# CoPE attention: the inclusive place sum first, anchors turned from the rounded places, and the lift ahead of the eighth relu term

## The chip, the cores and the metric

The kernel runs on 8 cores of one Trainium2 chip. Two cores share each of the four batches; both compute all of its attention and each returns 512 of its 1024 rows. No data passes between cores. The metric is the time of the slowest core for one execution, in microseconds of the device.

The engines are PE (TensorE), DVE (VectorE), ACT (ScalarE), POOL (GpSimd) and SP (SyncE), which here only issues DMAs. Each runs its own list of instructions in order, and semaphores order them between engines.

## The reference

One decoder layer: self attention, cross attention with contextual position encoding (CoPE), then a routed feed-forward. The change is in CoPE, for each of 16 heads:

```python
logits = jnp.einsum('bhqd,bhkd->bhqk', Q, K) / jnp.sqrt(jnp.asarray(d, Q.dtype))
gates = jax.nn.sigmoid(attn_logits)
pos = jnp.flip(jnp.cumsum(jnp.flip(gates, axis=-1), axis=-1), axis=-1)
pos = jnp.minimum(pos, npos_max - 1)
...
logits_int = jnp.einsum('bhqd,dn->bhqn', query, pos_emb)
logits_ceil = jnp.take_along_axis(logits_int, pos_ceil, axis=-1)
logits_floor = jnp.take_along_axis(logits_int, pos_floor, axis=-1)
w = pos - pos_floor
return logits_ceil * w + logits_floor * (1.0 - w)
scores = jax.nn.softmax(logits + cope(Q, logits, pos_emb), axis=-1)
```

A place is a running sum of gates over the keys, for each query; the position table is read at it by linear interpolation.

## The kernel before

The CoPE part works through 32 quads: a quad is one head and 512 queries, as four tiles of 128 queries. The keys are laid out as 128 partitions by 8 slots, so that each partition holds 8 neighbouring keys. A partition's 8 places lie close together, so one table position, the anchor (a multiple of 8), serves all of them: a one-hot matmul (`pick`) fetches 14 numbers around the anchor, and relu terms of the distance to the anchor (`BENDS`, eight of them) times the picked numbers give the interpolated value.

The program is a pipeline of tiles. While tile t of quad i is worked on, the places of quad i+1 are made:

- t = 0 and 1: PE makes four gate logits each (`gates`), ACT takes their tanh (`gate`) into the slots of `place`, then adds one to the four slots (`lift`), between the relu terms of the next tile (`past`; the last of them, on 1024 elements, is the eighth term). POOL adds slots up along a chain of six additions of 128x512 (`link`, `CHAIN`), three ahead of the adds of tile 1 and three ahead of the adds of tile 2. The fourth link writes slot 4, the sixth writes slot 7.
- t = 2: PE makes the place of slot 4 (`places`): slot 7, the partition's whole, summed over the partitions before it (the triangular tile `c_before`), plus slot 4 summed over the partitions up to and including this one (`c_upto`). DVE clamps it and rounds it (`near`) by adding 1.5 * 2^26, which leaves a multiple of 8, and subtracts that number again into `anchor`, with the columns reordered; `near_rest` makes the offset to the anchor and writes slot 4 anew.
- t = 3: PE transposes the anchors (`turn_anchor`), ACT casts them to bytes (`keep_anchor`, `c_anchorrows`), SP writes them to DRAM (`send_digits`, `t_digits`) and reads them back, each row repeated over 16 partitions (`load_hot`, `c_digits`), and DVE compares them with each partition's own number (`compare`, `c_hot`). The compared tile is what the `pick` of the next quad's first tile needs. POOL spreads the offset over the other slots (`spread`), half of the queries here and half at t = 0.

POOL also adds the seven products of each tile (`gather_up`). The order on each engine is written by hand in the `step` functions; nothing else schedules. PE's `pick(n + 1)` waits for `s_hot`, `places` waits for `s_chain`, and DVE's `compare` waits for the DMA. SP's queue has, one after the other, `load_table`, `send_digits`, two `load_hot`, `send_tables`, `load_v`.

Of the kernel before, what the change touches and what calls it, by code (L numbers as in the profile page):

```python
# [17 lines left out]
ALU = mybir.AluOpType  # L18
ACT = mybir.ActivationFunctionType
# [19 lines left out]
QT = 128  # L39
QUAD = 4 * QT  # L40
# [3 lines left out]
EIGHTS = 1.5 * 2.0 ** 26  # L44
# [7 lines left out]
BENDS = [(0, 4, 0, -4.0, -1.0, 7), (0, 3, 4, -6.0, -1.0, 6), (0, 2, 7, -8.0, -1.0, 5), (0, 1, 9, -10.0, -1.0, 4),  # L52
         (5, 3, 10, 0.0, 1.0, 9), (6, 2, 13, -2.0, 1.0, 10), (7, 1, 15, -4.0, 1.0, 11),
         (0, 8, 16, 2.0, 1.0, 8)]
# [853 lines left out]
def build_cope_attention(nc, q_parts, k_parts, v_heads, pos_emb, digit_rows, table_rows, reach, ident_dram):  # L908
# [7 lines left out]
    with ExitStack() as ctx:  # L916
        sb, ps, sem, sems = allocators(nc, ctx)
        ident = sb("c_ident", [128, 128])
        ident_r, neg_ident = sb("c_identr", [128, 128], F32R), sb("c_negident", [128, 128], F32R)
        before, upto = sb("c_before", [128, 128]), sb("c_upto", [128, 128])  # L920
# [2 lines left out]
        knots_whole, knots = sb("c_knotswhole", [128, 16, 16]), sb("c_knots", [128, 16, 16], F32R)  # L923
        whole_of = knots_whole[:, :, :].rearrange("p a m -> p m a")
        digit_row, digit = sb("c_digitrow", [1, 128]), sb("c_digit", [128, 1])
        thresholds = sb("c_thresholds", [128, len(BENDS)])
        q = [sb(f"c_q{r}", [128, QUAD], F32R) for r in range(3)]
        k = [sb(f"c_k{r}", [128, SEQ], F32R) for r in range(2)]
        v = [sb(f"c_v{s}", [128, 8, D_HEAD + 1]) for s in range(2)]
        place = [sb(f"c_place{s}", [128, 8, QUAD]) for s in range(2)]  # L930
        over = [sb(f"c_over{x}", [128, 24, QT]) for x in range(2)]
        rounded, anchor = sb("c_rounded", [128, QUAD]), sb("c_anchor", [128, QUAD])
        upper = [sb(f"c_upper{s}", [128, QUAD]) for s in range(2)]
        anchor_rows = sb("c_anchorrows", [128, QUAD], U8)
        digits = [sb(f"c_digits{x}", [128, 16, 128], U8) for x in range(2)]
# [2 lines left out]
        hot = [sb(f"c_hot{x}", [128, 16, 128]) for x in range(2)]  # L938
# [20 lines left out]
            sem(f"c_s{n}") for n in ("tableps", "gateps", "placeps", "anchorps", "pickps", "early", "scored", "logit", "peakps", "shifted", "pv"))  # L959
        s_tablesb, s_gate, s_lift, s_anchorsb, s_over, s_exp, s_norm = (  # L960
            sem(f"c_s{n}") for n in ("tablesb", "gate", "lift", "anchorsb", "over", "exp", "norm"))
        s_edge, s_anchor, s_near, s_hot, s_muxed, s_starthigh, s_start, s_prod, s_peak, s_rowmax, s_rden = (
            sem(f"c_s{n}") for n in ("edge", "anchor", "near", "hot", "muxed", "starthigh", "start", "prod", "peak", "rowmax", "rden"))
        s_chain, s_placed, s_add, s_merged, s_held = (sem(f"c_s{n}") for n in ("chain", "placed", "add", "merged", "held"))

        block = open_block(nc, ctx, sems)
# [13 lines left out]
        def after(eng, s, count):  # L980

            if count > 0:
                eng.wait_ge(s, count)
# [19 lines left out]
        def _(sp):  # L1003
# [38 lines left out]
            def send_digits(i, s):  # L1042

                sp.wait_ge(s_anchorsb, i + 1)
                sp.dma_start(digit_rows[s].rearrange("t p j -> p t j"), anchor_rows[:, :].rearrange("p (t j) -> p t j", t=4))\
                    .then_inc(s_digitrows, 16)

            def load_hot(i, s, t):

                x = t % 2  # L1050
                after(sp, s_hot, 4 * i + t - 1)
                if t == 0:
                    sp.sem_inc(s_hotfree, 1)
                    sp.wait_ge(s_digitrows, 16 * (i + 1))
                src = digit_rows[s, t].rearrange("(l h) j -> l (h j)", l=8).unsqueeze(1).to_broadcast([8, 16, 2048])
                sp.dma_start(digits[x][:, :, :], src).then_inc(s_hotload[x], 16)

# [34 lines left out]
        def _(pe):  # L1092
# [32 lines left out]
            def places(i, s, kept=None):  # L1125

                pe.wait_ge(s_gate, 8 * i + 8)
                if kept is not None:
                    pe.wait_ge(s_tablesb, kept)
                pe.wait_ge(s_chain, LINKS * (i + 1))  # L1130
                nc.tensor.matmul(gate_ps[:, :], before[:, :], place[s][:, 7, :], start=True, stop=False)
                nc.tensor.matmul(gate_ps[:, :], upto[:, :], place[s][:, 4, :], start=False, stop=True).then_inc(s_placeps, 1)

            def turn_anchor(i):

                pe.wait_ge(s_anchor, i + 1)
                pe.wait_ge(s_edge, 4 * i + 8)
                for t in range(4):
                    mm = nc.tensor.transpose(gate_ps[:, t * QT:(t + 1) * QT], anchor[:, t * QT:(t + 1) * QT], ident[:, :])
                mm.then_inc(s_anchorps, 1)  # L1140

            def pick(n, between):
# [124 lines left out]
        def _(act):  # L1267
# [8 lines left out]
            def gate(i, s, n):  # L1276

                act.wait_ge(s_gateps, 8 * i + n + 1)
                nc.scalar.activation(place[s][:, GATE_SLOT[n], :], gate_ps[:, :], ACT.Tanh, scale=0.5).then_inc(s_gate, 1)  # L1279

            def lift(i, s, n):

                act.wait_ge(s_gate, 8 * i + 4 * n + 4)
                a = place[s][:, 4 * n:4 * n + 4, :]
                nc.scalar.activation(a, a, ACT.Identity, bias=ones[:, 0:1]).then_inc(s_lift, 1)  # L1285

            def keep_anchor(i):

                act.wait_ge(s_anchorps, i + 1)
                after(act, s_digitrows, 16 * i)  # L1290
                nc.scalar.activation(anchor_rows[:, :], gate_ps[:, :], ACT.Copy).then_inc(s_anchorsb, 1)

            def past(n, which):

                i, s, t, x = where(n)
                act.wait_ge(s_placed, 4 * i + 2 * (t // 2) + 2)
                after(act, s_add, ADDS * (n - 1))
                if MIDDLE in which:
                    after(act, s_early, n - 1)
                for k in which:  # L1300
                    key, keys, at, _, sign, _ = BENDS[k]
                    nc.scalar.activation(over[x][:, at:at + keys, :], place[s][:, key:key + keys, t * QT:(t + 1) * QT], ACT.Relu,  # L1302
                                         scale=sign, bias=thresholds[:, k:k + 1]).then_inc(s_over, 1)
# [17 lines left out]
            def step(n):  # L1321
                i, s, t, x = where(n)
                more, most = i + 1 < QUADS, i + 2 < QUADS
                if live(n - 4):
                    norm(n - 4)
                if t == 3 and more:
                    keep_anchor(i + 1)
                if live(n - 2):
                    expo(n - 2)
                if t < 2 and more:  # L1330
                    for at in range(4):
                        gate(i + 1, 1 - s, 4 * t + at)
                        past(n + 1, PAST_AT[at])
                if t > 1 and most:
                    keep_table(i + 2, t - 2)
                if live(n + 1) and not (t < 2 and more):
                    past(n + 1, range(MIDDLE))
                    past(n + 1, (MIDDLE,))
                if t < 2 and more:
                    lift(i + 1, 1 - s, t)  # L1340

            for n in range(2):
                keep_table(0, n)
# [14 lines left out]
        def _(dve):  # L1358
            nc.vector.memset(ones[:, :], 1.0).then_inc(s_init, 1)
            nc.vector.memset(knots_whole[:, :, :], 0.0).then_inc(s_init, 1)  # L1360
            for k, (_, _, _, knot, _, _) in enumerate(BENDS):
                ins = nc.vector.memset(thresholds[:, k:k + 1], knot)
            ins.then_inc(s_init, 1)
            dve.wait_ge(s_const, 32)
            nc.vector.tensor_copy(ident_r[:, :], ident[:, :])
            nc.vector.tensor_scalar(neg_ident[:, :], ident[:, :], -1.0, None, ALU.mult).then_inc(s_init, 1)
# [8 lines left out]
            for m in range(2):  # L1375
                at = 10 + 2 * m
# [19 lines left out]
            def near(i):  # L1396

                dve.wait_ge(s_placeps, i + 1)
                nc.vector.tensor_scalar(gate_ps[:, :], gate_ps[:, :], 2.0 * NPOS + 6.0, -4.0, ALU.min, ALU.add).then_inc(s_edge, 1)
                dve.wait_ge(s_edge, 4 * i + 6)  # L1400
                after(dve, s_anchorps, i)
                nc.vector.tensor_scalar(rounded[:, :], gate_ps[:, :], 2.0 * NPOS - 6.0, EIGHTS, ALU.min, ALU.add).then_inc(s_edge, 1)
                dve.wait_ge(s_edge, 4 * i + 7)
                nc.vector.tensor_scalar(anchor[:, :].rearrange("p (t l h) -> p t h l", t=4, l=8),
                                        rounded[:, :].rearrange("p (t h l) -> p t h l", t=4, l=8), EIGHTS, None, ALU.subtract).then_inc(s_anchor, 1)

            def near_rest(i, s):

                dve.wait_ge(s_anchor, i + 1)
                nc.vector.scalar_tensor_tensor(out=rounded[:, :], in0=rounded[:, :], scalar=EIGHTS, in1=gate_ps[:, :],  # L1410
                                               op0=ALU.subtract, op1=ALU.subtract).then_inc(s_edge, 1)
                dve.wait_ge(s_edge, 4 * i + 8)
                nc.vector.tensor_scalar(upper[s][:, :], rounded[:, :], 0.0, None, ALU.is_le).then_inc(s_edge, 1)
                dve.wait_ge(s_edge, 4 * i + 9)
                nc.vector.scalar_tensor_tensor(out=place[s][:, 4, :], in0=upper[s][:, :], scalar=-4.0, in1=rounded[:, :],  # L1415
                                               op0=ALU.mult, op1=ALU.subtract).then_inc(s_near, 1)

            def compare(n, x, count):
# [638 lines left out]
```

## Time and profile before

| | us |
|---|---|
| median of 3 runs | 2620.83 |
| the runs | 2615.91 to 2662.01 |
| the profiled execution | 2621.11 |
| its span, slowest core (core 1) | 2619.4 |
| spans of the 8 cores | 2605.1 to 2619.4 |
| mean granted clock of TensorE, all cores | 0.924 to 0.928 |

The span runs from the first to the last instruction of a core; the execution adds 1.7 us to it. Busy times count an engine's own work, so an engine that waits for another shows a lower share. The granted clock is 1.00 at 2.4 GHz and 0.50 at 1.2 GHz. CoPE fills the span from about 760 us to about 2440 us.

### The profile page before, as it was taken

How to read it: one execution, taken by the hardware profiler on the slowest of the kernel's cores; microseconds unless marked ns; L12 is line 12 of the kernel's file. 1: busy time of each engine (PE TensorE's matmuls, PEld its weight loads, DVE VectorE, ACT ScalarE, POOL GpSimd, SP SyncE). 2: the span in 40 equal slices, each digit the busy share in tenths (PEclk: the TensorE clock that was granted, in tenths of full speed). 3: DMA queues.
4: the chain of work that ended last, by engine and by line, in shares of the span. 5: the costliest groups of instructions: out<-in, count | busy, mean ns of one | idle time of the engine just before them, and what ended most of it. 6: DMA issues, size and time to landing. Idle time of an engine off the chain costs nothing. (4 is left out here: it accounts for less than half of the span.)

```text
span 2619.4 us, 35737 instructions; the slowest of 8 cores (2605.1 to 2619.4 us)
## 1 busy us (share of the span) xinstructions
PE 2305.0 (88%) x12144; PEld 1648.0 (63%) x12144; DVE 1803.8 (69%) x3146; ACT 1206.6 (46%) x2046; POOL 1505.8 (57%) x1323
## 2 busy tenths in 40 slices
PE   7785999996935999999999999999999999999864
PEld 3563545553623777777777777777777777777621
DVE  2334444552434888888888888888888888888544
ACT  0241333332124566556655665665566556655210
POOL 0002334320014788878878887888788788878322
PEclk9896999998967999999999999999999999999876
DMA  7432121112412232222322222322223222222051
GB/s 194 97 88 89 56 58 50 56 43 63 117 48 51 47 70 50 48 63 57 55 48 62 60 51 44 74 50 50 62 56 57 48 61 62 51 44 54 3 151 60
DMA packets 491651, 166.98 MB, mean 64 GB/s; under 512 B 417730, under 2 KB 447170, under 8 KB 491470
## 3 DMA queue, kind: packets, MB, share of 16 engines
q1 hardware_dynamic: 473038, 162.60, 26.8%
q10 hardware_dynamic: 18432, 2.11, 0.5%
q8 instruction: 97, 1.59, 0.3%
q14 instruction: 84, 0.69, 0.1%
HBM read 117.14 MB, written 47.45 MB: 63 GB/s over the span
## 5 line engine op out<-in xcount | busy, mean ns | idle before, releaser
L1552 POOL TENSOR_TENSOR c_total<-c_total,c_over 128x384 f32<-128x384 f32 (+3 forms) x896 | 830.3, 927 | 179.1 <-DVE c_over L1455 67.4
L1302 ACT ACTIVATE c_over<-c_place,c_thresholds 128x384 f32<-128x384 f32 (+4 forms) x1024 | 553.5, 607 | 192.0 <-PE c_scoreps L1182 170.7
L1155 PEld LDWEIGHTS c_pickps<-c_table,c_hot 128*128 128x128 f32 x4096 | 490.1, 194 | 113.3 <-issue 67.6
L1155 PE MATMUL c_pickps<-c_table,c_hot 128*128 128x112 f32 x4096 | 497.8, 277 | 40.5 <-DVE c_hot L1421 19.9
L1542 POOL TENSOR_TENSOR c_place<-c_place 128x1024 f32<-128x1024 f32 (+1 forms) x128 | 267.7, 2112 | 150.3 <-DVE c_place L1415 150.3
L1455 DVE TENSOR_TENSOR c_over<-c_over,c_pickps 128x384 f32<-128x384 f32 (+3 forms) x896 | 341.5, 453 | 0.0
L1532 POOL TENSOR_TENSOR c_place<-c_place 128x512 f32<-128x512 f32 x192 | 245.5, 1279 | 49.7 <-ACT c_place L1285 31.0
L1430 DVE COPY_PREDICATED c_pickps<-c_upper,c_pickps 128x256 f32<-128x256 uint32 (+1 forms) x256 | 199.8, 826 | 93.0 <-PE c_pickps L1155 93.0
L694 POOL CAST a_q<-a_q 128x1024 fp32r<-128x1024 f32 x15 | 15.6, 1042 | 430.9 <-DMA a_k<-t_ka 397.6
L676 ACT ACTIVATE a_probs<-a_turnedps 128x1024 f32<-128x1024 f32 x128 | 131.1, 1024 | 283.6 <-PE a_turnedps L570 283.6
L1217 PEld LDWEIGHTS c_softps<-c_v,c_probs 128*128 128x128 f32 x2048 | 248.7, 193 | 9.8 <-issue 1.4
L1217 PE MATMUL c_softps<-c_v,c_probs 128*128 128x33 f32 x2048 | 241.9, 273 | 0.7 <-ACT c_o L1317 0.7
L1182 PE MATMUL c_scoreps<-c_over,c_ident 128*128 128x512 f32 x512 | 241.4, 594 | 0.0
L621 DVE TENSOR_REDUCE a_max<-a_peakps 128x1 f32<-128x1024 f32 x128 | 153.6, 1222 | 119.7 <-PE a_peakps L557 119.2
L1469 DVE TENSOR_REDUCE c_peak<-c_scoreps 128x128 f32<-128x1024 f32 x128 | 156.4, 1222 | 72.6 <-PE c_scoreps L1191 66.2
L1279 ACT ACTIVATE c_place<-c_gateps 128x512 f32<-128x512 f32 x256 | 151.7, 592 | 77.2 <-PE c_gateps L1122 77.2
L1421 DVE TENSOR_SCALAR c_hot<-c_digits,c_digit 128x2048 f32<-128x2048 uint8 x128 | 177.2, 1385 | 13.3 <-DMA c_digits<-t_digits 13.2
L1191 PE MATMUL c_scoreps<-c_total,c_ident 128*128 128x512 f32 x384 | 185.6, 592 | 0.0
L1174 PE MATMUL c_scoreps<-c_start,c_identr 128*128 128x512 f32 x512 | 167.1, 450 | 0.0
L1453 DVE TENSOR_TENSOR c_over<-c_over,c_pickps 128x512 f32<-128x512 f32 x256 | 163.7, 682 | 0.0
L1310 ACT ACTIVATE c_probs<-c_scoreps 128x1024 f32<-128x1024 f32 x128 | 130.9, 1023 | 66.8 <-PE c_scoreps L1204 66.8
L1445 DVE TENSOR_TENSOR c_total<-c_place,c_pickps 128x1024 f32<-128x1024 f32 x128 | 154.9, 1210 | 0.0
(213 smaller groups left out, 3344.0 us busy)
## 6 DMA issues: line engine op xcount, KB each, us to landing
c_digits<-t_digits SPq DMA_DIRECT2D x128, 256.0 KB
t_tables<-c_tablesb SPq DMA_DIRECT2D x64, 256.0 KB, 4.2
c_table<-t_tables SPq DMA_DIRECT2D x256, 56.0 KB, 6.2
a_q<-t_qa SPq DMA_DIRECT2D x16, 512.0 KB
a_k<-t_ka SPq DMA_DIRECT2D x16, 512.0 KB
c_q<-t_qb SPq DMA_DIRECT2D x64, 128.0 KB
c_k<-t_kb SPq DMA_DIRECT2D x32, 256.0 KB
t_kb<-m_out SPq DMA_DIRECT2D x16, 256.0 KB, 3.8
```

The costliest lines, as they stand in the source:

```text
L1155: mm = nc.tensor.matmul(pick_ps[:, h // 4, r * 8:(r + 1) * 8, 0:WIDTH], hot[t % 2][:, h, :], table[s][:, t * 16 + h, :, :], start=True, st ...
L1174: nc.tensor.matmul(score_ps[:, 4 * half:4 * half + 4, :], ident_r[:, :], start_at[x][:, part, :].unsqueeze(1).to_broadcast([128, 4, QT]), ...
L1182: mm = nc.tensor.matmul(score_ps[:, 4 * half:4 * half + 4, :], ident[:, :], over[x][:, 16 + 4 * half:20 + 4 * half, :], start=False, stop= ...
L1191: mm = nc.tensor.matmul(score_ps[:, 4 * half:4 * half + 4, :], ident[:, :], total[x][:, 4 * half:4 * half + 4, :], start=False, stop=True)
L1217: mm = nc.tensor.matmul(soft_ps[:, 256:256 + D_HEAD + 1], probs[x][:, key, :], v[s][:, key, :], start=(key == 0), stop=(key == 7))
L1302: nc.scalar.activation(over[x][:, at:at + keys, :], place[s][:, key:key + keys, t * QT:(t + 1) * QT], ACT.Relu, scale=sign, bias=threshold ...
L1421: nc.vector.tensor_scalar(hot[x][:, :, :], digits[x][:, :, :], digit[:, :], None, ALU.is_equal).then_inc(s_hot, 1)
L1430: ins = nc.vector.copy_predicated(pick_ps[:, :, :, at:at + width], far.unsqueeze(3).to_broadcast([128, 4, 32, width]), pick_ps[:, :, :, at ...
L1455: nc.vector.tensor_tensor(a, a, picked(col, keys), ALU.mult).then_inc(s_prod, 1)
L1532: nc.gpsimd.tensor_tensor(place[s][:, slot, :], place[s][:, slot, :], place[s][:, prev, :], ALU.add).then_inc(s_chain, 1)
L1542: nc.gpsimd.tensor_tensor(a, place[s][:, 4:5, cols].to_broadcast([128, keys, 256]), a, op).then_inc(s_placed, 1)
L1552: nc.gpsimd.tensor_tensor(a, a, b, ALU.add).then_inc(s_add, 1)
```

## The change

Four edits, all in CoPE:

1. `places` runs the inclusive sum (`c_upto` on slot 4) first, after the fourth link, and the exclusive sum (`c_before` on slot 7) second, after the sixth. Both accumulate into the same PSUM tile.
2. DVE no longer makes `anchor`. PE transposes `rounded` itself, ACT subtracts the rounding constant while casting (a bias of `-EIGHTS`), and the offset goes to a tile of its own.
3. The reordering of the columns, which the DVE pass did, is done by the write to DRAM, which becomes four DMAs, one for each tile of 128 queries.
4. `lift` runs ahead of the eighth relu term instead of after it.

```diff
-                sp.dma_start(digit_rows[s].rearrange("t p j -> p t j"), anchor_rows[:, :].rearrange("p (t j) -> p t j", t=4))\
-                    .then_inc(s_digitrows, 16)
+                for t in range(4):
+                    sp.dma_start(digit_rows[s, t].rearrange("(l h) j -> h l j", l=8), anchor_rows[:, t * 128:(t + 1) * 128])\
+                        .then_inc(s_digitrows, 16)
...
-                    sp.wait_ge(s_digitrows, 16 * (i + 1))
+                    sp.wait_ge(s_digitrows, 64 * (i + 1))
...
+                pe.wait_ge(s_chain, LINKS * i + 4)
+                nc.tensor.matmul(gate_ps[:, :], upto[:, :], place[s][:, 4, :], start=True, stop=False)
                 pe.wait_ge(s_chain, LINKS * (i + 1))
-                nc.tensor.matmul(gate_ps[:, :], before[:, :], place[s][:, 7, :], start=True, stop=False)
-                nc.tensor.matmul(gate_ps[:, :], upto[:, :], place[s][:, 4, :], start=False, stop=True).then_inc(s_placeps, 1)
+                nc.tensor.matmul(gate_ps[:, :], before[:, :], place[s][:, 7, :], start=False, stop=True).then_inc(s_placeps, 1)
...
-                pe.wait_ge(s_anchor, i + 1)
                 pe.wait_ge(s_edge, 4 * i + 8)
                 for t in range(4):
-                    mm = nc.tensor.transpose(gate_ps[:, t * QT:(t + 1) * QT], anchor[:, t * QT:(t + 1) * QT], ident[:, :])
+                    mm = nc.tensor.transpose(gate_ps[:, t * QT:(t + 1) * QT], rounded[:, t * QT:(t + 1) * QT], ident[:, :])
...
-                nc.scalar.activation(anchor_rows[:, :], gate_ps[:, :], ACT.Copy).then_inc(s_anchorsb, 1)
+                nc.scalar.activation(anchor_rows[:, :], gate_ps[:, :], ACT.Identity, bias=eights[:, 0:1]).then_inc(s_anchorsb, 1)
...
+                        if at == 3:
+                            lift(i + 1, 1 - s, t)
                         past(n + 1, PAST_AT[at])
...
-                if t < 2 and more:
-                    lift(i + 1, 1 - s, t)
...
-                dve.wait_ge(s_edge, 4 * i + 7)
-                nc.vector.tensor_scalar(anchor[:, :].rearrange("p (t l h) -> p t h l", t=4, l=8),
-                                        rounded[:, :].rearrange("p (t h l) -> p t h l", t=4, l=8), EIGHTS, None, ALU.subtract).then_inc(s_anchor, 1)
```

On PE, at t = 2 of each quad (`c_softps` with `c_v` is the product with the values, `c_scoreps` with `c_k` the logits of a tile), the list before:

```order
L1217 MATMUL c_softps<-c_v,c_probs 128x33 x8
L1164 MATMUL c_scoreps<-c_q,c_k 128x128 x8
L1131 MATMUL c_gateps<-c_place,c_before 128x512
L1132 MATMUL c_gateps<-c_place,c_upto 128x512
L1174 MATMUL c_scoreps<-c_start,c_identr 128x512 x4
L1182 MATMUL c_scoreps<-c_over,c_ident 128x512 x2
```

and PE's list at the same place now:

```order
L1218 MATMUL c_softps<-c_v,c_probs 128x33 x8
L1165 MATMUL c_scoreps<-c_q,c_k 128x128 x8
L1132 MATMUL c_gateps<-c_place,c_upto 128x512
L1134 MATMUL c_gateps<-c_place,c_before 128x512
L1175 MATMUL c_scoreps<-c_start,c_identr 128x512 x4
L1183 MATMUL c_scoreps<-c_over,c_ident 128x512 x2
```

The two place matmuls have changed places; nothing else of PE's list has moved.

On SP, from the table loads at the end of t = 2 to the byte loads of the next quad, the list before:

```order
L1040 DMA c_table<-t_tables 16x64x14 x8
L1045 DMA t_digits<-c_anchorrows 128x4x128
L1056 DMA c_digits<-t_digits 128x1x2048 x2
L1030 DMA t_tables<-c_tablesb 128x2x256 x2
L1024 DMA c_v<-t_vb 128x8x32
```

and SP's list at the same place now:

```order
L1040 DMA c_table<-t_tables 16x64x14 x8
L1046 DMA t_digits<-c_anchorrows 16x8x128 x4
L1057 DMA c_digits<-t_digits 128x1x2048 x2
L1030 DMA t_tables<-c_tablesb 128x2x256 x2
L1024 DMA c_v<-t_vb 128x8x32
```

Where one DMA wrote all anchors, four write a quarter of them each, ahead of the same loads.

## Rows read from the trace of the kernel before

**Rows 1.** The page: busy time of each engine, share of the span.

```profile
PE 2305.0 (88%) x12144; PEld 1648.0 (63%) x12144; DVE 1803.8 (69%) x3146; ACT 1206.6 (46%) x2046; POOL 1505.8 (57%) x1323
```

**Rows 2.** Who waited for whom: total us, times, longest us.

```profile
POOL c_place L1542 <- DVE c_place L1415: 150.3, 32, 8.0
...
PE c_gateps L1131 <- POOL c_place L1532: 48.2, 32, 7.0
...
PE c_pickps L1155 <- DVE c_hot L1421: 19.9, 31, 2.3
```

**Rows 3.** PE's timeline at t = 2: start, us, work, [idle before].

```profile
1517.99 1.09 PE L1164 MATMUL c_scoreps<-c_q,c_k 128*128 128x128 f32 x8
1520.36 2.05 PE L1131 MATMUL c_gateps<-c_place,c_before 128*128 128x512 f32 x2 [1.28 <-POOL c_place L1532]
1522.20 1.67 PE L1132 MATMUL c_gateps<-c_place,c_upto 128*128 128x512 f32 x2
...
1524.64 1.88 PE L1182 MATMUL c_scoreps<-c_over,c_ident 128*128 128x512 f32 x4
1526.36 1.88 PE L1191 MATMUL c_scoreps<-c_total,c_ident 128*128 128x512 f32 x4
```

**Rows 4.** POOL's timeline over one quad.

```profile
1480.14 4.14 POOL L1542 TENSOR_TENSOR c_place<-c_place 128x1024 f32<-128x1024 f32 x2 [4.62 <-DVE c_place L1415]
...
1497.35 7.42 POOL L1552 TENSOR_TENSOR c_total<-c_total,c_over 128x512 f32<-128x512 f32 x7 [0.30 <-DVE c_over L1455]
...
1516.10 4.12 POOL L1532 TENSOR_TENSOR c_place<-c_place 128x512 f32<-128x512 f32 x3
...
1531.36 4.14 POOL L1542 TENSOR_TENSOR c_place<-c_place 128x1024 f32<-128x1024 f32 x2 [4.60 <-DVE c_place L1415]
```

**Rows 5.** Stretches of two quads: length, busy of PE, PEld, DVE, ACT, POOL, then PEclk.

```profile
1521.00:1523.00 2.00, 2.00 (x3) 0.67 (x2) 2.00 (x5) 0.00 (x0) 1.71 (x3) 0.50 0.00 0
...
1128.00:1131.00 3.00, 3.00 (x16) 3.00 (x16) 0.64 (x3) 0.27 (x1) 3.00 (x2) 0.51 0.39 124
```

**Rows 6.** PE's timeline, the first place matmul of four of the quads.

```profile
898.90 2.04 PE L1131 MATMUL c_gateps<-c_place,c_before 128*128 128x512 f32 x2 [1.28 <-POOL c_place L1532]
...
1054.47 1.10 PE L1131 MATMUL c_gateps<-c_place,c_before 128*128 128x512 f32 x2 [1.33 <-POOL c_place L1532]
...
1104.13 2.04 PE L1131 MATMUL c_gateps<-c_place,c_before 128*128 128x512 f32 x2 [1.29 <-POOL c_place L1532]
...
2394.18 2.05 PE L1131 MATMUL c_gateps<-c_place,c_before 128*128 128x512 f32 x2 [1.51 <-POOL c_place L1532]
```

**Rows 7.** DVE's timeline, t = 2 and 3 of one quad, t = 3 of another.

```profile
1525.37 1.21 DVE L1404 TENSOR_SCALAR c_anchor<-c_rounded 128x512 f32<-128x512 f32 x1
1528.27 1.23 DVE L1469 TENSOR_REDUCE c_peak<-c_scoreps 128x128 f32<-128x1024 f32 x1 [1.70 <-PE c_scoreps L1191]
...
1539.07 1.35 DVE L1421 TENSOR_SCALAR c_hot<-c_digits,c_digit 128x2048 f32<-128x2048 uint8 x1
...
1228.96 1.49 DVE L1421 TENSOR_SCALAR c_hot<-c_digits,c_digit 128x2048 f32<-128x2048 uint8 x1 [0.39 <-DMA c_digits<-t_digits]
```

**Rows 8.** PE's timeline, the pick of a quad's first tile, in two quads.

```profile
1540.48 2.93 PE L1155 MATMUL c_pickps<-c_table,c_hot 128*128 128x112 f32 x24 [0.41 <-DVE c_hot L1421]
...
1126.00 4.08 PE L1155 MATMUL c_pickps<-c_table,c_hot 128*128 128x112 f32 x24 [2.27 <-DVE c_hot L1421]
```

**Rows 9.** SP's timeline: DMA issues, start and us until the sequencer is free.

```profile
122.76 5.13 SPq L324 DMA_DIRECT2D t_va<-s_vsb  x8
...
1225.22 1.25 SPq L1056 DMA_DIRECT2D c_digits<-t_digits  x2
...
1532.98 0.38 SPq L1045 DMA_DIRECT2D t_digits<-c_anchorrows  x1
1534.83 1.25 SPq L1056 DMA_DIRECT2D c_digits<-t_digits  x2
```

**Rows 10.** DMA issues by line: count, KB each, median us to landing.

```profile
t_digits<-c_anchorrows SPq DMA_DIRECT2D x32, 64.0 KB, 1.8
t_att<-c_o ACTq DMA_DIRECT2D x128, 16.0 KB, 2.9
```

More of the change, by code:

```diff
@@ L925, in build_cope_attention @@
         digit_row, digit = sb("c_digitrow", [1, 128]), sb("c_digit", [128, 1])
-        thresholds = sb("c_thresholds", [128, len(BENDS)])
+        thresholds, eights = sb("c_thresholds", [128, len(BENDS)]), sb("c_eights", [128, 1])
         q = [sb(f"c_q{r}", [128, QUAD], F32R) for r in range(3)]
@@ L931, in build_cope_attention @@
         over = [sb(f"c_over{x}", [128, 24, QT]) for x in range(2)]
-        rounded, anchor = sb("c_rounded", [128, QUAD]), sb("c_anchor", [128, QUAD])
+        rounded, offset = sb("c_rounded", [128, QUAD]), sb("c_offset", [128, QUAD])
         upper = [sb(f"c_upper{s}", [128, QUAD]) for s in range(2)]
@@ L961, in build_cope_attention @@
             sem(f"c_s{n}") for n in ("tablesb", "gate", "lift", "anchorsb", "over", "exp", "norm"))
-        s_edge, s_anchor, s_near, s_hot, s_muxed, s_starthigh, s_start, s_prod, s_peak, s_rowmax, s_rden = (
-            sem(f"c_s{n}") for n in ("edge", "anchor", "near", "hot", "muxed", "starthigh", "start", "prod", "peak", "rowmax", "rden"))
+        s_edge, s_near, s_hot, s_muxed, s_starthigh, s_start, s_prod, s_peak, s_rowmax, s_rden = (
+            sem(f"c_s{n}") for n in ("edge", "near", "hot", "muxed", "starthigh", "start", "prod", "peak", "rowmax", "rden"))
         s_chain, s_placed, s_add, s_merged, s_held = (sem(f"c_s{n}") for n in ("chain", "placed", "add", "merged", "held"))
@@ L1289, in keep_anchor @@
                 act.wait_ge(s_anchorps, i + 1)
-                after(act, s_digitrows, 16 * i)
-                nc.scalar.activation(anchor_rows[:, :], gate_ps[:, :], ACT.Copy).then_inc(s_anchorsb, 1)
+                after(act, s_digitrows, 64 * i)
+                nc.scalar.activation(anchor_rows[:, :], gate_ps[:, :], ACT.Identity, bias=eights[:, 0:1]).then_inc(s_anchorsb, 1)
             def past(n, which):
@@ L1361, in _ @@
             for k, (_, _, _, knot, _, _) in enumerate(BENDS):
-                ins = nc.vector.memset(thresholds[:, k:k + 1], knot)
-            ins.then_inc(s_init, 1)
+                nc.vector.memset(thresholds[:, k:k + 1], knot)
+            nc.vector.memset(eights[:, :], -EIGHTS).then_inc(s_init, 1)
             dve.wait_ge(s_const, 32)
@@ L1402, in near, with near_rest @@
                 nc.vector.tensor_scalar(rounded[:, :], gate_ps[:, :], 2.0 * NPOS - 6.0, EIGHTS, ALU.min, ALU.add).then_inc(s_edge, 1)
+            def near_rest(i, s):
                 dve.wait_ge(s_edge, 4 * i + 7)
-                nc.vector.tensor_scalar(anchor[:, :].rearrange("p (t l h) -> p t h l", t=4, l=8),
-                                        rounded[:, :].rearrange("p (t h l) -> p t h l", t=4, l=8), EIGHTS, None, ALU.subtract).then_inc(s_anchor, 1)
-            def near_rest(i, s):
-                dve.wait_ge(s_anchor, i + 1)
-                nc.vector.scalar_tensor_tensor(out=rounded[:, :], in0=rounded[:, :], scalar=EIGHTS, in1=gate_ps[:, :],
+                nc.vector.scalar_tensor_tensor(out=offset[:, :], in0=rounded[:, :], scalar=EIGHTS, in1=gate_ps[:, :],
                                                op0=ALU.subtract, op1=ALU.subtract).then_inc(s_edge, 1)
                 dve.wait_ge(s_edge, 4 * i + 8)
-                nc.vector.tensor_scalar(upper[s][:, :], rounded[:, :], 0.0, None, ALU.is_le).then_inc(s_edge, 1)
+                nc.vector.tensor_scalar(upper[s][:, :], offset[:, :], 0.0, None, ALU.is_le).then_inc(s_edge, 1)
                 dve.wait_ge(s_edge, 4 * i + 9)
-                nc.vector.scalar_tensor_tensor(out=place[s][:, 4, :], in0=upper[s][:, :], scalar=-4.0, in1=rounded[:, :],
+                nc.vector.scalar_tensor_tensor(out=place[s][:, 4, :], in0=upper[s][:, :], scalar=-4.0, in1=offset[:, :],
                                                op0=ALU.mult, op1=ALU.subtract).then_inc(s_near, 1)
```

## The prediction

> **What bounds the kernel now.** I read the busy table first [rows 1]. PE leads with 88% of the span, but that is a mean over stages, and a leading engine that still waits is not the whole answer. The list of waits shows two loops through CoPE [rows 2]. POOL waits for DVE's slot 4 in all 32 quads (150.3 us), and PE waits for POOL's chain ahead of the first place matmul in all 32 (48.2 us), 1.28 us in a usual one [rows 3]. So both POOL and PE stand still once a quad, each for something that the other had a part in. That is one closed loop: POOL spreads the offset, adds three tiles' products and six links; PE makes the places; DVE rounds them and makes the offset; POOL spreads it.
>
> The loop's length is read from POOL's timeline [rows 4]: 1480.14 to 1531.36 is 51.22 us. POOL works nearly without a break from 1480.14 to the end of the last link at about 1520.2 (1516.10 + 4.12); PE's place matmul starts at 1520.36 [rows 3], 0.16 us later. From there to the next spread are 11.0 us of PE and DVE. The whole loop is on the path that sets the end; whatever is taken from those 11.0 us is taken from each quad.
>
> The third thing to see is the clock. Behind the 1.28 us of idle PE, the granted clock is 0.50 (1.2 GHz) for the place matmuls [rows 5]: 1520.36 to 1524.64 for the place matmuls and the four that follow. At full clock a 128x512 float matmul takes 0.86 us (two matmuls, four records, in 1526.36 - 1524.64 = 1.72 us [rows 3]). What the drop costs is read off a quad without it: from the fast-clock pair at 1054.47 (1.10 us where the others show 2.04) to the next at 1104.13 are 49.66 us [rows 6], 1.56 us under the 51.22. Over all quads, 898.90 to 2394.18 is 1495.28 us for 29 quads, 51.56 us each. That mean is what I change, times 31.
>
> **The change, part by part.**
>
> *Place matmuls swapped.* The inclusive sum needs only the fourth link. That one ends near 1516.10 + 4.12 / 3 = 1517.5, while PE gets to the place matmuls at 1517.99 + 1.09 = 1519.08 [rows 3, 4]. So it starts at once, takes 0.86 us of a stretch in which PE stood idle, and only the other one is left behind the sixth link. Off the loop: 0.86 us a quad. PE's wait shrinks from 1.28 to 0.42 us.
>
> Whether the clock then holds: the trace has a wait of just that size in every quad, 0.41 us ahead of the pick of the first tile, and the pick behind it takes 2.93 us [rows 8], so the clock did not fall there. Nearest above are the 1.28 us waits, after which it fell in nearly all quads. 0.42 lies at the first, so I take the clock as held. That gives back 1.56 us in some nine quads of ten, 1.40 us on the mean. Bounds: 0 and 1.40.
>
> *The anchor pass off DVE.* It takes 1.21 us in this quad, and DVE waits 1.70 us for PE behind it, before the maximum [rows 7]. So it costs nothing now. With PE 2.4 us earlier it would have become DVE's late step (1.70 - 2.4 is below nothing): its removal is what lets the gain above through, and has no gain of its own. DVE's `near` then still starts behind the products of the tile, and about 1.4 us stay free. Price if that cover is gone: some 0.7 us. Transposing `rounded` instead of `anchor`, and a bias in ACT's cast, change no count and no shape: nothing.
>
> *The lift ahead of the eighth relu term.* POOL starts the second three links right behind its adds, at 1516.10 with no wait [rows 4], so it does not wait for the lift, which in this quad had ended before; the relu term comes 2 us later and is needed by DVE in the next tile, some 7 us on. Nothing either way.
>
> *One DMA becomes four.* This is the term that costs. The path is transposes, cast, write, load, compare, pick. The cast's end lets SP issue the write at 1532.98, the write lands 1.8 us later, and SP issues the loads at 1534.83 [rows 9, 10]. The four writes are issued one after another, and the loads wait for all. How long one issue takes when others stand behind it: from below, 0.38 us, this very DMA's own [rows 9]; from above, 0.65, the eight 64 KB stores out of SBUF in 5.13 us [rows 9]. I take 0.55, nearer to the upper, because that row has issues back to back. Three more make 1.65 us (1.15 to 1.95). Landing of the last: 1.8 as now; the 16 KB stores of the output take 2.9 [rows 10], which is the upper bound, 1.1 us more.
>
> What hides it: DVE's compare ran at 1539.07 right behind its products, without a wait [rows 7]. In the quad at 1228.96 it did wait for the load, and ran 3.74 us after the issue at 1225.22 [rows 7, 9]. By that the bytes of the quad shown were there at 1534.83 + 3.74 = 1538.57 at the earliest, so at most 0.5 us is free. Some quads have none, since they wait already; I take 0.4. Exposed: 1.65 - 0.4 = 1.25 us a quad (0.65 to 1.6; with the slow landing 2.7).
>
> Nothing takes that up again. The pick waits for the compare directly, 0.41 us in the usual quad [rows 8]; and POOL waits 0.30 us for the first product of that tile [rows 4], so the delay goes into POOL's share of the loop in full. Behind it in SP's queue are the table writes and the values' load, which have many us.
>
> *The clock at the pick.* PE's wait there grows from 0.41 to 0.41 + 1.25 = 1.66 us. In the one shown with 2.27 us the clock went to 0.51 [rows 5, 8] and 24 records of the pick took 4.08 instead of 2.93 us; with what follows about 1.5 us. After 0.41 us it stayed. 1.66 lies between; the work on both sides of this wait is dense, unlike that ahead of the place matmuls, so I take 0.1 us on the mean, with 0 and 1.5 as bounds.
>
> The Trainium skill has a rule that speaks against this edit: in "DMA: Bandwidth & Descriptors", section "Anatomy of one DMA — SWDGE (gpsimd) path", each DMA bears a fixed cost of about 2.0 us for setup and completion, whatever its size. By it, were the four served one after another, the sum would get 3 x 2.0 = 6.0 us instead of 1.65, an estimate from that page. The eight stores issued in 5.13 us speak for overlapped completions.
>
> **Sum.** 51.56 - 0.86 - 1.40 + 1.25 + 0.10 = 50.65 us, 0.91 less, times 31 = 28 us. The profiled execution of 2621.1 and the median of 2620.8 are the same for this purpose: 2621 - 28 = 2593. The change removes 2.26 us from each quad and gives 1.35 back in another place. Its own range, with the exposed delay at 0.65 to 1.6 and the clock at the pick costing up to 0.5, is 2571 to 2616.
>
> **The rivals.**
>
> *The writes are hidden.* If four short issues cost little, or the bytes are there earlier than I read, nothing is exposed: 31 x 2.26 = 70 us, 2551. For it: the write's own issue of 0.38 us. Against: three of those already exceed the 0.5 us free.
>
> *The clock falls at the pick.* The four writes come late by the upper bounds, PE's wait goes past 2 us, and the place at which the clock drops moves from the place matmuls to the pick. With 1.6 exposed and 1.5 of clock, the quad is 51.56 - 2.26 + 3.1 = 52.4: 26 us slower, 2647. With the landing of 2.9 us as well, 53.5: 60 us, 2681. It is slower than before as soon as exposed delay and clock together pass 2.26 us.
>
> *The swap doesn't do what it says.* The 0.42 us left ahead of the second place matmul still lets the clock fall, at this place where the matmuls ahead of it are short. It then runs one place matmul and the next four slowly, 0.43 + 0.54 = about 1.0 us: 2593 + 31 = 2624. For it: no wait under 1.2 us is seen at this very place. Against: 0.41 us elsewhere never did it.
>
> *The writes are served one after another.* Each takes its 1.8 us [rows 10] to land before the next begins: 5.4 more, less 0.4, plus 1.5 for the clock, less 2.26, is 4.2 us a quad, 131 us: 2752. The page named above would give about the same with its 2.0 us.
>
> **How the numbers follow.** Forecast 0.57; writes hidden 0.15; clock at the pick 0.14 (0.04 of it beyond 2%); swap without the clock 0.10; one after another 0.02; 0.02 for what I have not seen. A measurement here tells about 2%, 52 us: faster means under 2568, slower over 2673. Faster: the hidden case and the tail of the forecast that reaches it, 0.22. Slower: 0.05. Within: 0.73. The range from 2553 to 2642 leaves out half of the hidden case and the worse half of the clock's.
>
> **What the profile after would show.** The inclusive matmul at full length of 0.59 us a record with no wait ahead, and a wait of about 0.4 us for the chain ahead of the other; granted clock 1.00 through the places, and a mean clock above 0.95 in CoPE. SP's four writes some 0.55 us apart, and its loads 3.4 us after the first of them instead of 1.85. The compare waiting for the DMA in nearly all quads, about 1.25 us, and PE ahead of that pick 1.7 us instead of 0.41. POOL's spread to spread near 50.6 us. I am wrong if the compare does not wait (faster), if the clock is 0.50 at the pick in most quads, or still 0.50 at the places (slower).

## The result and the profile after

The changed kernel is slower by 1%: 1.0096 of the time before, with an interval of 1.0062 to 1.0131 (20 runs of each; the medians, 2661.32 and 2624.81 us, include executions in which a die's clock was disturbed, which the ratio leaves out). By the ratio that is some 25 us. The profiled execution took 2644.03 us, its slowest core 2642.3 us, 14 us more than the next of the eight:

```profile
core 2: 2628.3 us, clock 0.931
core 3: 2642.3 us, clock 0.930
...
die 0 (median of its cores): 2622.5 us, clock 0.933
die 1 (median of its cores): 2615.7 us, clock 0.935
```

The busy shares hardly move, against [rows 1]. DVE loses 11 us of work, and the core is no faster for it. The anchor pass had taken 29.8 us, but the compares, as many as before, take 192.4 us where they took 177.2; the last section says why:

```profile
PE 2298.8 (87%) x12144; PEld 1662.3 (63%) x12144; DVE 1792.7 (68%) x3115; ACT 1215.9 (46%) x2046; POOL 1507.4 (57%) x1323
```

The waits show where to look (total us, times, longest us); they answer to [rows 2]:

```profile
PE c_pickps L1156 <- DVE c_hot L1419: 87.2, 31, 5.9
...
DVE c_hot L1419 <- DMA c_digits<-t_digits: 76.9, 35, 9.3
POOL c_place L1540 <- DVE c_place L1413: 73.4, 32, 5.6
...
PEld c_gateps L1134 <- POOL c_place L1530: 37.3, 32, 2.2
```

POOL's wait for slot 4 has halved, from 150.3 to 73.4 us. PE's wait for the compared tile has grown from 19.9 to 87.2, and behind it is a DMA. PE's timeline at t = 2 is what the swap was meant to give; it answers to [rows 3]:

```profile
1518.75 1.09 PE L1165 MATMUL c_scoreps<-c_q,c_k 128*128 128x128 f32 x8
1519.67 1.07 PE L1132 MATMUL c_gateps<-c_place,c_upto 128*128 128x512 f32 x2
1521.03 1.12 PE L1134 MATMUL c_gateps<-c_place,c_before 128*128 128x512 f32 x2 [0.28 <-POOL c_place L1530]
...
1524.65 1.88 PE L1192 MATMUL c_scoreps<-c_total,c_ident 128*128 128x512 f32 x4
```

The inclusive sum runs at once, 0.28 us of idle time are left ahead of the other (0.42 expected), and every matmul has its full-clock length. On DVE the anchor pass is gone, and the maximum still has a wait ahead of it, 1.47 us, as worked out; compare [rows 7]:

```profile
1524.41 0.69 DVE L1403 TENSOR_SCALAR c_rounded<-c_gateps 128x512 f32<-128x512 f32 x1
1526.57 1.22 DVE L1467 TENSOR_REDUCE c_peak<-c_scoreps 128x128 f32<-128x1024 f32 x1 [1.47 <-PE c_scoreps L1192]
...
1485.70 1.28 DVE L1451 TENSOR_TENSOR c_over<-c_over,c_pickps 128x512 f32<-128x512 f32 x2
1488.49 1.49 DVE L1419 TENSOR_SCALAR c_hot<-c_digits,c_digit 128x2048 f32<-128x2048 uint8 x1 [1.51 <-DMA c_digits<-t_digits]
...
1540.04 1.29 DVE L1419 TENSOR_SCALAR c_hot<-c_digits,c_digit 128x2048 f32<-128x2048 uint8 x1 [2.59 <-DMA c_digits<-t_digits]
```

The last three lines are t = 3 of two quads: the compare waits 1.51 and 2.59 us for its bytes. SP's queue says why; compare [rows 9]:

```profile
1480.90 2.44 SPq L1046 DMA_DIRECT2D t_digits<-c_anchorrows  x4
1484.60 1.31 SPq L1057 DMA_DIRECT2D c_digits<-t_digits  x2
...
1531.37 2.44 SPq L1046 DMA_DIRECT2D t_digits<-c_anchorrows  x4
1535.09 1.31 SPq L1057 DMA_DIRECT2D c_digits<-t_digits  x2
```

Four writes take 2.44 us to issue, 0.61 each, and the loads go out 3.70 us after the first, where it was 1.85. PE stands at the pick for it, in the same two quads:

```profile
1490.03 2.93 PE L1156 MATMUL c_pickps<-c_table,c_hot 128*128 128x112 f32 x24 [2.13 <-DVE c_hot L1419]
...
1541.39 4.82 PE L1156 MATMUL c_pickps<-c_table,c_hot 128*128 128x112 f32 x21 [3.02 <-DVE c_hot L1419]
```

Behind the first wait the pick takes 2.93 us, as in [rows 8]; behind the second 4.82. The granted clock (the first of the last three columns) of the places and of these two picks, in stretches of the same core:

```profile
1519.00:1524.00 5.00, 4.72 (x19) 2.73 (x19) 5.00 (x11) 2.51 (x7) 4.57 (x5) 1.00 0.00 0
...
1490.00:1493.00 3.00, 2.97 (x26) 2.97 (x27) 2.31 (x2) 0.86 (x1) 2.86 (x3) 1.00 0.63 182
...
1541.00:1544.00 3.00, 2.61 (x12) 2.62 (x13) 3.00 (x3) 0.33 (x1) 3.00 (x3) 0.50 0.51 152
```

The drop to 1.2 GHz has left the places and come up at the pick. Counted over 240 quads of the eight cores (30 full quads each). A quad is measured from one first place matmul to the next, and the compare meant is the one of the next quad's first tile, for which the pick waits:

| kernel | us a quad | end of the compare after DVE's last product, us | us at 1.2 GHz a quad | quads with any |
|---|---|---|---|---|
| before | 51.45 | 1.48 | 3.45 | 88% (at the places) |
| changed | 51.85 | 3.32 | 2.09 | 50% (at the pick) |

### The profile page after: what moved, and what is told of

Its sections match the earlier page's. It is cut to its first block and busy times, and to the rows that moved or that the text cites. A ratio compares the mean times of both kernels' runs of the same rounds, so it can differ in the third digit from the quotient of the medians.

```text
span 2642.3 us, 35769 instructions; the slowest of 8 cores (2612.2 to 2642.3 us)
## 1 busy us (share of the span) xinstructions
PE 2298.8 (87%) x12144; PEld 1662.3 (63%) x12144; DVE 1792.7 (68%) x3115; ACT 1215.9 (46%) x2046; POOL 1507.4 (57%) x1323
## 5 line engine op out<-in xcount | busy, mean ns | idle before, releaser
L1550 POOL TENSOR_TENSOR c_total<-c_total,c_over 128x384 f32<-128x384 f32 (+3 forms) x896 | 797.3, 890 | 284.1 <-DVE c_over L1453 172.3
L1156 PEld LDWEIGHTS c_pickps<-c_table,c_hot 128*128 128x128 f32 x4096 | 529.0, 207 | 182.3 <-DVE c_hot L1419 112.9
L1156 PE MATMUL c_pickps<-c_table,c_hot 128*128 128x112 f32 x4096 | 537.0, 290 | 109.7 <-DVE c_hot L1419 87.2
L1540 POOL TENSOR_TENSOR c_place<-c_place 128x1024 f32<-128x1024 f32 (+1 forms) x128 | 301.9, 2379 | 73.4 <-DVE c_place L1413 73.4
L1419 DVE TENSOR_SCALAR c_hot<-c_digits,c_digit 128x2048 f32<-128x2048 uint8 x128 | 192.4, 1503 | 76.9 <-DMA c_digits<-t_digits 76.9
L1318 ACT ACTIVATE c_o<-c_softps,c_rden 128x32 f32<-128x32 f32 x128 | 36.8, 287 | 319.5 <-DVE c_rden L1479 319.5
L1175 PE MATMUL c_scoreps<-c_start,c_identr 128*128 128x512 f32 x512 | 155.4, 425 | 0.0
```

What stands on the lines that cost most here:

```text
L1156: mm = nc.tensor.matmul(pick_ps[:, h // 4, r * 8:(r + 1) * 8, 0:WIDTH], hot[t % 2][:, h, :], table[s][:, t * 16 + h, :, :], start=True, st ...
L1419: nc.vector.tensor_scalar(hot[x][:, :, :], digits[x][:, :, :], digit[:, :], None, ALU.is_equal).then_inc(s_hot, 1)
L1540: nc.gpsimd.tensor_tensor(a, place[s][:, 4:5, cols].to_broadcast([128, keys, 256]), a, op).then_inc(s_placed, 1)
L1550: nc.gpsimd.tensor_tensor(a, a, b, ALU.add).then_inc(s_add, 1)
```

## The experiments

I had three theories. A: the swap gives its two terms in full, and the four writes lose them again, by the moment at which the loads are issued and by the clock behind the longer wait. B: the anchor pass had to go for the swap to pay. C: neither the swap nor the writes matter much. The same counts as above, for all kernels that were timed, with the ratio to the kernel before:

| kernel | ratio | interval | us a quad | compare's end | us at 1.2 GHz |
|---|---|---|---|---|---|
| e1, swap alone | 0.9698 | 0.9679 to 0.9717 | 48.96 | 1.44 | 0.03 |
| e2, four writes alone | 1.0200 | 1.0147 to 1.0253 | 52.88 | 2.79 | 3.79 |
| e3, changed, one write | 0.9739 | 0.9650 to 0.9828 | 49.02 | 1.45 | 0.10 |
| e4, changed, early load | 0.9718 | 0.9645 to 0.9792 | 48.93 | 1.39 | 0.04 |
| e5, changed, four writes in order | 0.9927 | 0.9895 to 0.9959 | 50.89 | 2.76 | 1.28 |
| e6, changed, two writes in order | 0.9762 | 0.9651 to 0.9872 | 49.32 | 1.72 | 0.16 |
| e7, changed, six fillers at the pick | 1.0112 | 1.0067 to 1.0157 | 51.95 | 3.80 | 1.07 |
| e9, before, four fillers at the places | 0.9804 | 0.9776 to 0.9832 | 49.89 | 1.48 | 0.12 |
| e10, changed, nine fillers at the pick | 1.0086 | 1.0031 to 1.0142 | 51.70 | 3.77 | 0.64 |
| e11, changed, again | 1.0097 | 1.0054 to 1.0139 | 51.91 | 3.36 | 2.08 |

The last two columns account for the one before them. Take e1's 48.96 us and add what the compare's end moved against e1 and half of the added time at 1.2 GHz, an estimate of what that clock costs. That gives 51.87 for the changed kernel (51.85 measured), 50.91 for e5 (50.89), 49.31 for e6 (49.32), 51.84 for e7 (51.95) and 51.60 for e10 (51.70).

**e1: the swap alone**, on the kernel before.

```diff
+                pe.wait_ge(s_chain, LINKS * i + 4)
+                nc.tensor.matmul(gate_ps[:, :], upto[:, :], place[s][:, 4, :], start=True, stop=False)
                 pe.wait_ge(s_chain, LINKS * (i + 1))
-                nc.tensor.matmul(gate_ps[:, :], before[:, :], place[s][:, 7, :], start=True, stop=False)
-                nc.tensor.matmul(gate_ps[:, :], upto[:, :], place[s][:, 4, :], start=False, stop=True).then_inc(s_placeps, 1)
+                nc.tensor.matmul(gate_ps[:, :], before[:, :], place[s][:, 7, :], start=False, stop=True).then_inc(s_placeps, 1)
```

> The kernel before with only the two place matmuls swapped; the anchor pass, the single write and the order of the lift stay. Theory A (the swap is worth its two terms, 0.86 us off the loop and the clock held at the places, and all the loss of the changed kernel comes from the four writes): 51.5 - 2.26 = 49.2 us a quad, some 70 us faster than before, ratio about 0.973; clock 1.00 at the places in all quads. Theory B (the anchor pass, which now is the late step on DVE, was what the swap needed to lose): DVE's maximum starts up to 0.7 us later each quad, 49.9 us, some 50 us faster, ratio 0.981. Theory C (the swap brings little, and the writes cost little): ratio 0.99 to 1.00.

Ratio 0.9698, median 2542.38 us: by the ratio some 79 us below the kernel before. Its spans lie close together, 2521.8 to 2540.3. PE's waits in one of its quads, and POOL's whole loop:

```profile
1504.75 2.93 PE L1156 MATMUL c_pickps<-c_table,c_hot 128*128 128x112 f32 x24 [0.41 <-DVE c_hot L1422]
1535.74 1.13 PE L1133 MATMUL c_gateps<-c_place,c_before 128*128 128x512 f32 x2 [0.25 <-POOL c_place L1533]
```

```profile
1495.62 4.15 POOL L1543 TENSOR_TENSOR c_place<-c_place 128x1024 f32<-128x1024 f32 x2 [2.13 <-DVE c_place L1416]
...
1544.34 2.36 POOL L1543 TENSOR_TENSOR c_place<-c_place 128x1024 f32<-128x1024 f32 x1 [2.12 <-DVE c_place L1416]
```

Spread to spread is 48.72 us; 51.22 - 0.86 - 1.56 = 48.80 was worked out from [rows 3, 4, 6]. A holds. B falls: the anchor pass is still there and costs nothing that is seen.

**e2: four writes alone**, on the kernel before.

```diff
-                sp.dma_start(digit_rows[s].rearrange("t p j -> p t j"), anchor_rows[:, :].rearrange("p (t j) -> p t j", t=4))\
-                    .then_inc(s_digitrows, 16)
+                for t in range(4):
+                    sp.dma_start(digit_rows[s, t], anchor_rows[:, t * 128:(t + 1) * 128]).then_inc(s_digitrows, 16)
...
-                    sp.wait_ge(s_digitrows, 16 * (i + 1))
+                    sp.wait_ge(s_digitrows, 64 * (i + 1))
...
```

> The kernel before with only the write of the anchors cut into four DMAs of 16 KB, one for each tile, columns already in order. Theory A: the loads go out 1.9 us later, PE waits 1.8 us more at the first tile's pick and the clock falls there in half of the quads; with the drop at the places kept, 51.5 + 1.8 + 0.8 = 54.1 us a quad, 80 us slower, ratio 1.03. Theory C: within 0.5% of before.

Slower by 2.0%, less than A's 3%. These writes keep the rows in order and go out faster than those of the changed kernel, 1.77 us for four:

```profile
1184.24 1.77 SPq L1046 DMA_DIRECT2D t_digits<-c_anchorrows  x4
1187.14 1.25 SPq L1056 DMA_DIRECT2D c_digits<-t_digits  x2
```

The loads go out 2.90 us after the first write. The compare's end is 1.3 us later than before, where I had 1.8, and the clock fell at the pick in a third of the quads (79 of 240), where I had half. The drop at the places, which I had kept, came in 137 quads only, against 212 before. C falls. So the pattern of the write is a cost of its own, 0.61 against 0.44 us an issue.

**e3: the changed kernel with one write.** The reordering of the columns is left out, so the digits come in another order.

```diff
-                for t in range(4):
-                    sp.dma_start(digit_rows[s, t].rearrange("(l h) j -> h l j", l=8), anchor_rows[:, t * 128:(t + 1) * 128])\
-                        .then_inc(s_digitrows, 16)
+                sp.dma_start(digit_rows[s].rearrange("t p j -> p t j"), anchor_rows[:, :].rearrange("p (t j) -> p t j", t=4))\
+                    .then_inc(s_digitrows, 16)
...
-                    sp.wait_ge(s_digitrows, 64 * (i + 1))
+                    sp.wait_ge(s_digitrows, 16 * (i + 1))
...
```

> The changed kernel with the anchors written by one DMA, as before. The reordering of the columns is left out, so the digits come in another order; all other work is the same. Theory A: loads 1.85 us after the write's issue again, the compare waits as rarely as before, clock 1.00 everywhere in CoPE: 49.2 us a quad, 70 us faster than before, ratio 0.973. Theory B: the same 0.973, and ahead of the swap alone by up to 20 us. Theory C: about as the changed kernel, ratio 1.01.

0.9739, and 49.02 us a quad against 48.96 of e1. The removed anchor pass and the earlier lift, which e3 has and e1 has not, together change nothing that can be told.

**e4: the early load.** The changed kernel with its columns reordered and its four writes as they are; each load waits for its own tile's write, and the fourth write goes behind the first load.

```diff
-                    send_digits(i + 1, 1 - s)
+                    send_digits(i + 1, 1 - s, (0, 1, 2))
                     load_hot(i + 1, 1 - s, 0)
+                    send_digits(i + 1, 1 - s, (3,))
                     load_hot(i + 1, 1 - s, 1)
...
-                    sp.wait_ge(s_digitrows, 64 * (i + 1))
+                sp.wait_ge(s_written[t], 16 * (i + 1))
...
```

> The changed kernel with its four writes, but each on a semaphore of its own: the loads of a tile wait for that tile's write alone, and the fourth write is issued behind the first load. Theory A: the first load goes out about 1.9 us after the first write's issue instead of 3.7, so the compare waits 0 to 0.3 us and most of the loss is gone: 49.4 us a quad, ratio 0.975 to 0.98. Theory C (something else about small writes or their traffic, not the moment at which the loads are issued): ratio stays at 1.00 to 1.01.

SP's queue in it:

```profile
1525.17 1.84 SPq L1048 DMA_DIRECT2D t_digits<-c_anchorrows  x3
1527.14 0.65 SPq L1059 DMA_DIRECT2D c_digits<-t_digits  x1
1527.84 0.54 SPq L1048 DMA_DIRECT2D t_digits<-c_anchorrows  x1
1528.48 0.63 SPq L1059 DMA_DIRECT2D c_digits<-t_digits  x1
```

The load goes out 1.97 us after the first write, and the ratio is 0.9718. The same four small writes, without the wait for the last of them, cost nothing. What costs is the moment of the load.

**e5 and e6: four and two writes in order**, on the changed kernel, again without the reordering.

```diff
...
+                    sp.dma_start(digit_rows[s, t], anchor_rows[:, t * 128:(t + 1) * 128]).then_inc(s_digitrows, 16)
```

```diff
...
+                for h in range(2):
+                    sp.dma_start(digit_rows[s, 2 * h:2 * h + 2].rearrange("t p j -> p t j"),
+                                 anchor_rows[:, h * 256:(h + 1) * 256].rearrange("p (t j) -> p t j", t=2)).then_inc(s_digitrows, 16)
...
```

> The changed kernel with four writes that keep the rows in order; the reordering of the columns is left out. In the split alone the four were issued in 1.77 us, in the changed kernel in 2.44 us. Theory D (number of issues and their pattern both count, through the moment of the last issue): loads go out about 3.1 us after the first write's issue, the wait at the pick is some 0.6 us shorter than in the changed kernel and the clock falls there in a fifth to a third of the quads: 50.3 to 50.8 us a quad, ratio to before 0.985 to 0.99. Rival E (the reordered rows themselves are slow, so in order nothing is lost): ratio 0.97 to 0.975.

> The same with two writes of 32 KB, each two tiles, rows in order; the reordering is left out. Theory D: one more issue of 0.45 us, of which 0.3 to 0.5 is free: 48.9 to 49.3 us a quad, ratio 0.97 to 0.977, the clock at the pick falls in few quads. Rival E: 0.97 as well, but then with four writes too.

One, two, four and four reordered writes give 49.02, 49.32, 50.89 and 51.85 us a quad. The second write costs 0.3, since the load was nearly late already; the third and fourth 1.6 together; the reordering 1.0 more. Rival E falls. e5 came out a little above what was expected: a ratio of 0.9927 (0.985 to 0.99) and 50.89 us a quad (50.3 to 50.8), with the clock low in 35% of the quads (a fifth to a third).

**e7 and e10: filling the wait at the pick**, on the changed kernel. Matmuls into an unused part of a PSUM tile keep PE at work while it waits; `FILL` is six in e7 and nine in e10.

```diff
+                if t == 3 and more:
+                    for _ in range(FILL):
+                        nc.tensor.matmul(soft_ps[:, 384:512], ident[:, :], ident[:, :], start=True, stop=True)
```

> The changed kernel with six matmuls of 128x128 into an unused part of a PSUM tile, about 1.3 us, in the stretch in which PE waits for the compare. Theory F (of the 2.9 us that a quad of the changed kernel loses to the swap alone, 1.9 is the wait and 1.0 the clock that falls behind it): the wait's end stays, the clock stays at 1.00 in most quads, 50.9 us a quad, some 30 us faster than the changed kernel, ratio to before about 0.99 to 1.00. Rival G (the clock costs nothing there, the rest is DMA traffic that lands late): as the changed kernel, 1.01.

> The changed kernel with nine such matmuls, about 1.9 us, ahead of the pick of a quad's first tile, where six left 0.8 us of idle time and the clock still fell in a quarter of the quads. Theory F: it falls in fewer than a tenth, and against the unchanged copy that runs beside it (below) a quad is 0.7 to 1.0 us shorter, 20 to 30 us, unless the loads land later again as with six. Rival G: no difference to that copy.

> The changed kernel as it is, on the same chip as the two above: 51.8 us a quad, the clock low in half of the quads, compare late by 1.6 us more than before, ratio about 1.01.

The unchanged copy repeats the result, 1.0097. The fillers did what they should to the clock: 2.08 us at 1.2 GHz a quad become 1.07 and 0.64, and quads with a drop 50%, 23% and 12% (under a tenth expected for e10). The time did not follow, 1.0112 and 1.0086. In both, the loads went out some 0.25 us later on the mean than in the copy, and the compare's end moved from 3.36 to 3.80 and 3.77 us. Why they went out later stays open. As totals these two runs decide nothing; with the later compare counted they fit the account above. Within one kernel the clock can be priced all the same. Of the changed kernel's quads whose compare ended 2.9 to 3.3 us behind the products, 102 without a drop took 50.70 us, and 78 with a full one 52.22. So a drop at the pick costs 1.5 us. In e10 the undropped quads of that group took 50.70 us as well.

**e8: another form of the compare**, on the changed kernel.

```diff
-                nc.vector.tensor_scalar(hot[x][:, :, :], digits[x][:, :, :], digit[:, :], None, ALU.is_equal).then_inc(s_hot, 1)
+                nc.vector.scalar_tensor_tensor(out=..., in0=..., scalar=digit[:, :], in1=ones[:, 0:1].to_broadcast([128, 2048]),
+                                               op0=ALU.is_equal, op1=ALU.min).then_inc(s_hot, 1)
```

> The changed kernel with the compare of the bytes written as an instruction of two operands (is equal, then the lesser of that and one), which gives the same result. In the changed kernel the compare's end comes in steps, whatever the moment at which it starts, as if it had to wait for the POOL instruction under way. If it is the form of the instruction that waits, its length is now the same in all quads, perhaps 2.1 us instead of 1.3, and PE's wait varies smoothly. If not, its length varies as before, 1.3 to 1.8 us.

2804.45 us: the form takes at least 2.34 us instead of 1.27. But its length varies too, 2.3 to 2.7 us in nearly all quads, and its end still comes in steps (last section). That it is this form of instruction that makes the steps is ruled out.

**e9: filling the wait at the places**, on the kernel before.

```diff
+                if kept is not None:
+                    for _ in range(4):
+                        nc.tensor.matmul(soft_ps[:, 384:512], ident[:, :], ident[:, :], start=True, stop=True)
                 pe.wait_ge(s_chain, LINKS * (i + 1))
```

> The kernel before with four matmuls of 128x128 into an unused part of a PSUM tile, about 0.9 us, ahead of the wait for the sixth link at t = 2; the order of the place matmuls stays. It separates the swap's two terms: the wait's length for the loop stays, only PE's idle time shrinks from 1.28 to about 0.4 us. Theory F (the clock drop costs 1.4 to 1.6 us a quad): clock 1.00 at the places, 49.9 us a quad, 45 us faster than before, ratio 0.983. Rival G (the clock costs little, the swap's gain is the shorter path): ratio 0.995 to 1.00.

```profile
1548.60 1.11 PE L1132 MATMUL c_softps<-c_ident 128*128 128x128 f32 x8
1549.96 1.12 PE L1134 MATMUL c_gateps<-c_place,c_before 128*128 128x512 f32 x2 [0.25 <-POOL c_place L1535]
1550.92 1.02 PE L1135 MATMUL c_gateps<-c_place,c_upto 128*128 128x512 f32 x2
```

PE works on numbers that nobody reads, and the kernel is 2.0% faster. The quad goes from 51.45 to 49.89 us: the clock alone is 1.56, and what e1 has beyond it, 0.93, is the matmul taken off the loop. The clock fell at the places in 6 of the 240 quads, against 212 before. Theory F holds, G falls.

## Why the prediction was wrong

The forecast was 2593 us, 28 less than before, in a range from 2553 to 2642. Measured were some 25 us more than before, and a median of 2661. By its steps:

- *The loop* through POOL, PE and DVE, as the thing that bounds: right. e1's 48.72 against 48.80.
- *The swap*, 0.86 and 1.40 us: right, and a little low. e9 and e1 give 1.56 for the clock and 0.93 for the path, 2.49 against 2.26.
- *The clock held at the places*: right. No quad of the changed kernel has a drop there.
- *The anchor pass and the lift*, no gain of their own: right (e1 against e3). But the prediction also held that the pass would become DVE's late step and that its removal lets the swap's gain through. That is wrong: e1 keeps the pass and has the whole gain.
- *The path of the four writes*, and that nothing takes the delay up again: right in kind, and the first term that was mis-sized. I put a back-to-back issue at 0.55 us, and it took 0.61; the pattern, which I had not priced, made it so (0.44 in order). The loads went out 1.87 us later on the mean. I took 0.4 us of the delay as free, and in the end nothing of it was: the compare's start moved by 1.73 us, and the compare itself grew from 1.37 to 1.48 us, since it waits for POOL (last section). Its end moved by 3.32 - 1.48 = 1.84 us, against 1.25, past the upper bound of 1.6.
- *The clock at the pick*, 0.10 us: this is the step that failed most. I took 1.66 us as the length of PE's wait and argued that the dense work around it would mostly leave the clock alone. No wait of that length came. PE's shortest usual wait was 2.13 to 2.16 us, and many were 3.0. At the 54 picks of the kernel before and e1 with a wait of 1.0 to 1.6 us the clock did not fall once; at the 137 of the changed kernel with 2.1 to 2.2 us it fell 60 times. Over all quads that is 2.09 us at half clock on the mean: 2.09 / 2 = 1.04 us a quad, ten times the term. This is the case that I had as the second rival, and gave 0.14.
- *The sum*: 51.45 - 2.49 + 1.84 + 1.04 = 51.84, where 51.85 was measured. The forecast had 50.65.
- *From the quad to the time*: 31 x 0.40 is 12 us, and the kernel lost some 25. I multiplied a mean of one core, and the metric is the slowest of eight. In the runs that the ratios count (twelve of the changed kernel, fifteen of the kernel before beside e5 to e8), the mean of the eight cores rose from 2610 to 2625 us, and the slowest core's distance from that mean from 11 to 23 us. No term of mine stood for the second half. That the exposed DMA alone spreads the cores isn't shown: in e5 the compare waits for it in all 240 quads, and the distance is 12 us. What spreads them stays open.

The page of the Trainium skill that I weighed, "DMA: Bandwidth & Descriptors", section "Anatomy of one DMA — SWDGE (gpsimd) path", has its fixed 2.0 us from DMAs that GpSimd issues; these are SP's. The figure fits the single landing (1.8 us here) and not a sum over four: three more writes delayed the load by 1.85 us and not by 6.0.

## What to carry to other kernels

Before cutting one DMA into several, look at what waits for the last of them: count the issues, take a back-to-back row for each, and look for another order in which the consumer waits for its own piece alone (e4). Of an edit that makes one wait shorter and another longer, price the clock at both, since a drop can move with the wait. And where the metric is the slowest core, compare the cores' spread as well as their mean: here it made up half of the loss.

Of the kernels that do the whole work the fastest are e1 (0.9698) and e4 (0.9718); nothing tells them apart, and e1 is one swap.

## What the runs showed of the hardware

Filling 1.28 us of idle PE with 0.9 us of useless matmuls kept the clock at 1.00 in 234 of 240 quads and gained 1.56 us a quad on the mean (e9).

A DMA of 16 KB from SBUF to DRAM was issued every 0.44 us with rows in order and every 0.61 us with rows reordered in DRAM; the single 64 KB one took 0.38.

The compare's end comes in steps. In the changed kernel 180 of 240 ended 2.9 to 3.3 us behind the products and 42 between 3.6 and 4.1, with 1 between these; one that began earlier was longer, as the two rows of the result show: 1.51 + 1.49 us and, on the next step, 2.59 + 1.29. What sets the steps is POOL. These are its additions beside the first of the two compares:

```profile
1487.90 0.99 POOL L1550 TENSOR_TENSOR c_total<-c_total,c_over 128x384 f32<-128x384 f32 x1
...
1489.04 1.52 POOL L1550 TENSOR_TENSOR c_total<-c_total,c_over 128x256 f32<-128x256 f32 x1
```

The compare started at 1488.49 with the first addition under way, and ended 1.09 us after that one's end (1489.98 against 1488.89). So did nearly all of the long ones: of 176 of these compares that took over 1.32 us, 170 ended 1.08 or 1.09 us behind the end of the addition that was under way when they started. In e8, of 146 that took over 2.38 us, 135 ended 2.15 us behind it. So the compare waits for the addition under way. It holds the other way round as well: the second addition, begun while the compare ran, took 1.52 us where 0.73 is usual, and ended 0.58 us behind the compare. For PE it means that a DMA 0.1 us later can cost 0.9.
